# Bias row and recurrent term copied into PSUM by ScalarE instead of added by matmuls

**Trace summary.** The page is one execution under the profiler, slowest core; times in us unless marked ns, Lnnn a source line. Parts: engine busy times, 40 slices in busy tenths (PEclk is TensorE's granted clock), DMA queues, the critical chain, the costliest instruction groups (busy, mean ns, idle before and its releaser), DMA issues.

```text
span 3465.0 us, 82201 instructions; the slowest of 8 cores (3457.2 to 3465.0 us)
## 1 busy us (share of the span) xinstructions
PE 3342.7 (96%) x26788; PEld 2445.0 (71%) x26788; DVE 1950.9 (56%) x5205; ACT 1399.7 (40%) x3350; POOL 424.7 (12%) x382
## 2 busy tenths in 40 slices
PE   2899999999999999999999999999799999999997
PEld 1677777777777777777777777777487878878853
DVE  3555555555555555565565555554455555555458
ACT  0345445445445445444444544544422222222222
POOL 2211111111111111111111111110000000000013
PEclk8999999999999999999999999999899999999999
DMA  8866666666666666666657555551422222222348
GB/s 197 184 155 150 143 142 165 142 142 161 145 143 164 143 141 162 146 141 162 135 128 188 140 126 137 144 134 44 144 81 70 77 80 65 80 71 68 110 155 283
DMA packets 422373, 466.88 MB, mean 135 GB/s; under 512 B 315664, under 2 KB 348432, under 8 KB 411472
## 3 DMA queue, kind: packets, MB, share of 16 engines
q1 hardware_dynamic: 414864, 436.32, 47.8%
q0 software_dynamic: 6976, 25.17, 5.4%
q10 hardware_dynamic: 128, 0.13, 0.0%
HBM read 354.46 MB, written 75.63 MB: 124 GB/s over the span
## 4 chain that ended last, share of the span: by engine, by line
PE 91%; DVE 4%; DMA 2%; issue 2%; ACT 1%; SPq 1%; DVEq 0%; POOL 0%; ACTq 0%; POOLq 0%
PE PB L945 26%; PE PA L922 25%; PE PB L894 7%; PE PA L881 7%; PE PA L1006 6%; PE PA L990 5%; PE PA L934 3%; PE PB L963 3%; PE PB L1006 3%; PE PB L990 2%; PE PA L1055 1%; PE PB L1055 1%; DMA lnf<-lnb 1%; DVE cb L711 1%; SPq L260 0%
## 5 line engine op out<-in xcount | busy, mean ns | idle before, releaser
L818 ACT ACTIVATE ex<-PA 128x512 bf16<-128x512 f32 (+15 forms) x2048 | 799.7, 397 | 1181.5 <-PE PA L881 1176.6
L922 PE MATMUL PA<-lnf,wb 128*128 128x512 bf16 x4096 | 1047.2, 380 | 73.6 <-DMA lnf<-lnb 73.6
L945 PE MATMUL PB<-wb,lnf 128*128 128x256 bf16 x8192 | 1064.4, 273 | 0.2 <-DVE va L646 0.2
L945 PEld LDWEIGHTS PB<-wb,lnf 128*128 128x128 bf16 x8192 | 765.6, 98 | 78.8 <-issue 3.5
L922 PEld LDWEIGHTS PA<-lnf,wb 128*128 128x128 bf16 x4096 | 387.6, 98 | 374.3 <-issue 77.7
L646 DVE CAST va<-PB 128x256 bf16<-128x256 f32 x1024 | 435.1, 425 | 373.5 <-PE PB L945 358.7
L881 PE MATMUL PA<-qb,kf 128*128 128x512 bf16 (+15 forms) x2048 | 561.1, 280 | 3.2 <-ACT ex L818 2.8
L465 POOL TENSOR_SCALAR lnb<-xs,nm,rs 128x1024 bf16<-128x1024 f32 x256 | 306.3, 1197 | 1976.4 <-ACT rs L748 1976.4
L668 DVE TENSOR_TENSOR ex<-ex,mtab 128x64 bf16<-128x64 bf16 x1024 | 213.8, 209 | 485.4 <-ACT ex L818 479.3
L662 DVE CAST kf<-PA 128x512 bf16<-128x512 f32 x512 | 350.2, 684 | 169.1 <-PE PA L922 166.7
L894 PEld LDWEIGHTS PB<-ex,va 128*65 128x65 bf16 x4096 | 333.2, 112 | 146.7 <-issue 5.4
(11 more groups left out here) (131 smaller groups left out, 2997.1 us busy)
## 6 DMA issues: line engine op xcount, KB each, us to landing
xs<-xg SPq DMA_DIRECT2D x256, 512.0 KB, 5.0
wb<-wscr SPq DMA_DIRECT2D x60, 1536.0 KB, 7.9
xs<-xm SPq DMA_DIRECT2D x32, 512.0 KB, 3.9
x1d<-xs SPq DMA_DIRECT2D x32, 512.0 KB, 2.6
x1r<-x1d SPq DMA_DIRECT2D x32, 512.0 KB, 6.8
y<-x1r SPq DMA_DIRECT2D x32, 512.0 KB, 6.7
rbt<-rd SPq DMA_DIRECT2D x64, 128.0 KB, 4.3
ofd<-nrm SPq DMA_DIRECT2D x64, 128.0 KB, 6.5
```

What stands on the lines that cost most here:

```text
L818: sc.activation(sub3(ex[A % NEX], 512 * pl + vs, [256, 2], [1, 256 - vs]), sub3(SP2[pl], vs, [256, 2], [1, 256 - vs]), AF.Exp, scale=1.0 / ...
L922: mm = te.matmul(k_bank(u, k), wb[u % 2][:, 256 * dmc + 128 * hl:256 * dmc + 128 * (hl + 1)], lnf[b % 2][:, 2048 * dmc + 512 * g4:2048 * d ...
L945: mm = te.matmul(VP[G % 2], lnf[b % 2][:, 2048 * dmc + 128 * i:2048 * dmc + 128 * (i + 1)], wb[u % 2][:, 2048 + 256 * dmc:2048 + 256 * (dm ...
```

**Starting point.**

| | before |
|---|---|
| time, median of 3 runs | 3474.0 us |
| lowest, highest | 3471.5, 4060.6 us |
| span of the profiled execution (slowest core) | 3465.0 us |
| spans of the 8 cores | 3457.2 to 3465.0 us |
| TensorE busy | 3342.7 us (96%) |
| VectorE busy | 1950.9 us (56%) |
| ScalarE busy | 1399.7 us (40%) |
| mean granted TensorE clock | 0.989 to 0.990 |
| chain that ended last, by engine | PE 91%, DVE 4%, DMA 2%, issue 2%, ACT 1% |

**Task.**

```python
# x: (16, 2048, 1024) float32
att = causal_attention(layernorm(x))        # 16 heads of 64
x = x + layernorm(att @ w_u + b_u)

def ffn(x):                                 # x = layernorm(x): 16 steps of 2048 rows
    def step(c, xt):
        ft = sigmoid(xt @ wf.T + c @ uf.T + bf)
        it = sigmoid(xt @ wi.T + c @ ui.T + bi)
        gt = tanh(xt @ wc.T + c @ uc.T + bc)
        return ft * c + it * gt
    c_final = scan(step, c0, x)
    return tanh(einsum('tbo', x @ wo.T) + c_final @ uo.T + bo)

x = x + layernorm(ffn(layernorm(x)))
```

**Change tried.** A float32 copy of `b_u`, broadcast to 128 partitions (`buf32`), is loaded by one DMA after attention. ScalarE copies it into `PT[3]` ahead of each of the 29 tiles of the gate stage; the 16 matmuls then start with `start=False` and add upon it, and the 2 bias matmuls fall away. The three tiles at the end of attention stay as they were. In the last stage the recurrent term is held in float32 (`cuo`), and in bfloat16 (`cub`) for tiles 0 and 1, which keep their matmuls. Tiles 2 and 3 add upon the PSUM tiles in which the term was computed. From tile 4 on, ScalarE copies `cuo` into the PSUM tile right after the tanh that frees it.

```diff
--- before.py
+++ after.py
@@ -153,7 +153,9 @@
     l2b = lnb[0:2]
     bu_row = at("bu_row", 1024, BF16, o_lnb + 4096)
     bo_row = at("bo_row", 1024, BF16, o_lnb + 6144)
-    cuo = [at(f"cuo{i}", 1024, BF16, o_avs + 2048 * i) for i in range(2)]
+    buf32 = at("buf32", 1024, F32, o_avs + 4096)
+    cuo = [at(f"cuo{i}", 1024, F32, o_avs + 4096 * i) for i in range(2)]
+    cub = [at(f"cub{i}", 1024, BF16, o_qb + 2048 * i) for i in range(2)]
     hs = [at(f"hs{i}", 1024, F32, o_lnf1 + 4096 * i) for i in range(8)]
     x1r = [at(f"x1r{i}", 1024, F32, o_lnf0 + 4096 * i) for i in range(8)]
     l2f = [l2[3], l2[2], l2[1], l2[0]] + l2x + oft
@@ -231,6 +233,9 @@
         s_cuo = sem("s_cuo")
         s_cuoe = sem("s_cuoe")
         s_wo = sem("s_wo")
+        s_bf = sem("s_bf")
+        s_seed = sem("s_seed")
+        s_hseed = sem("s_hseed")
         s_h = sem("s_h")
         s_frs = sem("s_frs")
         s_fl = [sem(f"s_fl{i}") for i in range(8)]
@@ -401,6 +406,9 @@
                         store_l2(w // 2 - 1)
 
 
+            sp.wait_ge(s_nst, 16 * 64)
+            sp.dma_start(out=buf32, in_=bass.AP(bu_d.tensor, bu_d.offset, [[0, 128], [1, 1024]])
+                         ).then_inc(s_bf, 16)
             for t in range(NT):
                 for m in range(8):
                     w = UPRE + 2 * t + (m >= 5)
@@ -839,7 +847,13 @@
                         shift_x(w)
                     if 1 <= w <= UPRE and r == 2:
                         l2_rs(w - 1)
+            def seed_u(w):
+                sc.wait_ge(s_x1, w)
+                sc.copy(PT[3], buf32).then_inc(s_seed, 1)
+
             sc.wait_ge(s_small, 48)
+            sc.wait_ge(s_bf, 16)
+            seed_u(UPRE)
             for t in range(NT):
                 for m in range(8):
                     n = 8 * t + m
@@ -857,8 +871,12 @@
                                   bias=bgate[:, 16 + m:17 + m]).then_inc(s_gact, 1)
                     if m in (1, 5) and w < NU:
                         shift_x(w)
+                    if m in (3, 6) and UPRE + 2 * t + (1 if m == 3 else 2) < NU:
+                        seed_u(UPRE + 2 * t + (1 if m == 3 else 2))
+            sc.wait_ge(s_c, NF)
             for st in range(2):
                 sc.wait_ge(s_cuo, st + 1)
+                sc.copy(cub[st], PT[2 + st])
                 sc.copy(cuo[st], PT[2 + st]).then_inc(s_cuoe, 1)
 
             for f in range(NU):
@@ -866,6 +884,11 @@
                 if f >= 8:
                     sc.wait_ge(s_y, f - 7)
                 sc.activation(hs[f % 8], PT[f % 4], AF.Tanh).then_inc(s_h, 1)
+                if f + 4 < NU:
+                    if f < 2:
+                        sc.wait_ge(s_cuoe, 2)
+                    sc.wait_ge(s_h, f + 1)
+                    sc.copy(PT[f % 4], cuo[f % 2]).then_inc(s_hseed, 1)
 
         @blk.tensor
         def _(te):
@@ -956,15 +979,20 @@
                         te.wait_ge(s_brow, 32)
                         te.wait_ge(s_vev, KVS)
                         te.wait_ge(s_kev, KVS // 2)
+                    elif w < UPRE:
+                        te.wait_ge(s_x1, w)
                     else:
-                        te.wait_ge(s_x1, w)
+                        te.wait_ge(s_seed, w - UPRE + 1)
                 for dc in range(dc0, dc1):
                     for j in range(2):
-                        te.matmul(PT[3][:, 512 * j:512 * (j + 1)],
-                                  oft[t % 2][:, 256 * dc + 128 * st:256 * dc + 128 * (st + 1)],
-                                  W["wu"][:, 1024 * dc + 512 * j:1024 * dc + 512 * (j + 1)],
-                                  start=(dc == 0), stop=False, skip_group_check=True)
-                if dc1 == 8:
+                        mm = te.matmul(PT[3][:, 512 * j:512 * (j + 1)],
+                                       oft[t % 2][:, 256 * dc + 128 * st:256 * dc + 128 * (st + 1)],
+                                       W["wu"][:, 1024 * dc + 512 * j:1024 * dc + 512 * (j + 1)],
+                                       start=(dc == 0 and w < UPRE), stop=(dc == 7 and w >= UPRE),
+                                       skip_group_check=True)
+                if dc1 == 8 and w >= UPRE:
+                    mm.then_inc(s_u, 1)
+                elif dc1 == 8:
                     for j in range(2):
                         mm = te.matmul(PT[3][:, 512 * j:512 * (j + 1)], ones1[0:1, :],
                                        bu_row[0:1, 512 * j:512 * (j + 1)],
@@ -1048,21 +1076,26 @@
                 if f == 0:
                     te.wait_ge(s_wl["wo"], 32)
                     te.wait_ge(s_gact, NF)
+                if f in (2, 3):
+                    te.wait_ge(s_cuoe, f - 1)
                 if f >= 4:
-                    te.wait_ge(s_h, f - 3)
+                    te.wait_ge(s_hseed, f - 3)
                 for ic in range(8):
                     for h in range(2):
-                        te.matmul(PT[f % 4][:, 512 * h:512 * (h + 1)],
-                                  l2f[k % 8][:, 256 * ic + 128 * st:256 * ic + 128 * (st + 1)],
-                                  W["wo"][:, 1024 * ic + 512 * h:1024 * ic + 512 * (h + 1)],
-                                  start=(ic == 0), stop=False, skip_group_check=True)
+                        mm = te.matmul(PT[f % 4][:, 512 * h:512 * (h + 1)],
+                                       l2f[k % 8][:, 256 * ic + 128 * st:256 * ic + 128 * (st + 1)],
+                                       W["wo"][:, 1024 * ic + 512 * h:1024 * ic + 512 * (h + 1)],
+                                       start=(ic == 0 and f < 2), stop=(ic == 7 and f >= 2),
+                                       skip_group_check=True)
+                if f >= 2:
+                    mm.then_inc(s_wo, 1)
 
             def add_cuo(f):
                 st = f % 2
                 te.wait_ge(s_cuoe, 2)
                 for h in range(2):
                     mm = te.matmul(PT[f % 4][:, 512 * h:512 * (h + 1)], identb,
-                                   cuo[st][:, 512 * h:512 * (h + 1)],
+                                   cub[st][:, 512 * h:512 * (h + 1)],
                                    start=False, stop=True, skip_group_check=True)
                 mm.then_inc(s_wo, 1)
 
@@ -1087,7 +1120,6 @@
             add_cuo(1)
             for f in range(2, NU):
                 wo_tile(f)
-                add_cuo(f)
 
     return nc
 
```

**After the run.** About level: a run takes 0.4% less time than it did.

The change made the kernel 0.4% faster: the ratio of the times is 0.996, with a 95% interval of 0.9948 to 0.9972. The median after is 3457.7 us. Left out of the ratio are the executions in which one half of the chip ran at a lower granted clock (up to 4060.6 us before, 3727.0 us after); the four others before took 3469.7 to 3474.0 us, with a median of 3470.8 us, and the seven others after 3454.9 to 3459.8 us, with a median of 3457.4 us.

The account below looks back on a forecast made before the run. TensorE was taken to bound the kernel where the change acts; 3474 - 12.5 (gate stage) - 6 (projection) + 1 (second pair of copies) = 3456.5 us, predicted as 3457 us, range 3445 to 3470 us.

Parts of the forecast that it names:

- The price of a pair of matmuls in the gate stage: Gate stage, TensorE: each removed pair of 128x512-wide bias matmuls priced by throughput, 95 matmuls in 20 us, at about 0.43 us.
- The step that the copies of the bias cost nothing: Gate stage: ScalarE, three quarters idle, makes copies of about 1.0 us each early enough that TensorE loses nothing.
- the 12.5 us: Gate stage: gain from removing 29 bias pairs at 0.43 us each, expected to come through whole.
- The projection, forecast 6 - 1 = 5 us: Output projection: 6 us gained from removing 30 recurrent-term pairs, less 1 us for the second pair of copies.
- the 6 us: Output projection: about half of 12.9 us counted as gain, since VectorE and DMA have little room for faster tiles.
- The pause for the second pair of copies of the recurrent term: Output projection: these copies stand once in TensorE's way, adding 1 us.
- The rival: Gate stage: seeds ahead of gate functions delay the recurrence 1.2 us per tile, plus 35 us, 3496 us; no separate chance given.

**Which steps of the forecast failed, though the time came near it.**

The kernel before was taken at 3474.0 us, the time after forecast at 3457 us (17 us less), and it is 3457.7 us. Part of this agreement is luck. 3474.0 us was the highest of the four times before that enter the ratio; between the medians of those that enter it, 3470.8 and 3457.4 us, the gain is 13.4 us. And within it two large terms were wrong and cancelled: the removed bias matmuls were worth 6.1 us more than forecast, and the first copy of the bias, forecast to cost nothing, cost 6.4 us on the slowest core.

The main cause of the gain is that TensorE bounds the stage of the gates, where the bias matmuls stood in its chain one behind the other: without them the stage fell from 793.4 to 781.0 us, the mean of the cores, which is 12.4 of the 16.2 us that the two changed stages gave.

- **The price of a pair of matmuls in the gate stage, forecast 0.43 us, was 0.64 us: mis-sized.** It was taken from the throughput of matmuls on all 128 rows, 95 in 20 us (0.21 us each makes 0.42 us a pair, where 0.43 us was written). The bias pair works on a single row; the chain of the kernel before shows it at 0.53 us, with 0.11 us more on the block behind it (2.73 against 2.62 us). The other one-row bias pair of that kernel, between 128x512 matmuls in the last stage, cost 0.63 us as well, so it is the single row that is dear and not the neighbours. The removal was worth 29 x 0.64 = 18.6 us and not 12.5 us. In the output projection, where the pair was of full 128 rows, the chain before has 0.43 us, and there the price held. On the plain matmuls, 16 in 3.45 us is 0.216 us each; the Trainium skill, page "TensorE: Matmul & The Clock Gate", section "Wait — 56ns, not 53.3ns?", states 215.7 ns from start to start for 512 columns at 2.4 GHz, and the trace agrees.
- **The step that the copies of the bias cost nothing, because "each seed is issued a gate block or more ahead of the matmuls that need it", failed for the first of the 29.** Its source is loaded late, on a queue that first waits for GpSimd. TensorE stood idle for 4.73 us on the slowest core and did the tile in 5.30 us instead of 3.62 us, 6.4 us in all. The forecast had 0. So the 12.5 us did not "come through whole": the stage gave 18.6 - 6.4 = 12.2 us there. The 28 others were not waited for, as forecast.
- **The projection, forecast 6 - 1 = 5 us, gave 3.8 us on the mean of the cores and 1.9 us on the slowest one.** The direction was the one forecast, that what comes behind TensorE has little room for faster tiles, and the size was somewhat too large; the 6 us was a guess at about half of 12.9 us. TensorE finished its part 10.7 us sooner, but the tail behind its last matmul grew from 16.4 to 23.3 us. VectorE's own waits for ScalarE's tanh, the first aside, were only 9.6 us in the whole stage before (3.6 us after): from them it could gain 9.6 us at most, and it gained 6.0 us. On the slowest core it then waited 4.8 us more for GpSimd, which waited for loads of the residual input that were held up behind the stores of the results (6.7 to 9.1 us each), waited 1.3 us longer ahead of its first tile, and was 2.0 us faster in its residual instructions: 1.9 us in all. The pause for the second pair of copies of the recurrent term, forecast at 1 us, cost 2.4 us of TensorE's time: 0.9 us of wait and 1.5 us of slower matmuls after it.
- **Parts that were not forecast: where the gate stage begins, and the last stores.** The slowest core after began it at 2520.9 us and the slowest before at 2517.7 us. The code ahead is the same, and the cores of one execution differ by more than this, so it is taken as a difference between executions. One trace of each kernel can't prove that. From VectorE's last instruction to the end of the span it took 1.9 us more (5.0 against 3.1 us, the mean of the cores).

On core 1 (gate stage begun at 2517.3 us before, 2520.9 us after) the terms add up to what the trace has: 12.3 us from the gate stage, plus 1.9 us from projection and tail, minus 3.5 us for the later start is 10.7 us, and VectorE's last instruction ended at 3461.7 us before and 3451.1 us after, 10.6 us sooner.

The rival, that the copies stand in ScalarE's queue ahead of the gate functions and delay the recurrence, by which the time would be 3496 us, is refuted by the trace: TensorE's waits for the state, from 2700 us to the end, were 3.5 + 1.6 = 5.1 us before and are 3.3 + 1.7 = 5.0 us after.

**What stays open.** How much of the projection's limit is VectorE's own work and how much the loop of stores and loads is not separated: the busy share and the waits of VectorE speak for the first, the chain that ended last for the second, and no kernel with less of either was run. The loads of `x1r` may be late because the DMA engines are nearly full (0.87 to 0.93 of their time from 3340 to 3420 us) or because the load queue waits for old stores in order (its waits for stores were 60.3 us before on core 7 and 69.2 us after on core 1); a run with more buffers for the results, and one without the loads, would separate the two, and neither was made. That the 6.4 us at the gate stage's start would come back with an earlier load, or with bias matmuls kept for that one tile, is arithmetic on one trace. The two halves of the change were not timed apart.

**What to carry to other kernels.**

Price a matmul that is to be removed from rows of its own shape, by the distance from what stands ahead of it to what follows: a pair on one row cost 0.64 us here where a pair on 128 rows cost 0.43 us. When a matmul is replaced by a copy, look for the first copy: 28 of 29 were free, and the first, whose source was loaded on a busy queue, cost a third of the 18.6 us that the removal was worth in that stage. Where the engine behind TensorE has only a few microseconds of waits in a stage, faster matmuls can give little more than those waits, and the rest turns into a longer tail; and look for the loop of stores and loads that comes next. Compare a forecast with the gain, and not only with the time: the time before has its own spread.

**What the hardware showed that was not expected.**

- Two matmuls on a single row cost 0.63 to 0.64 us, in both places where the kernel before has them, and two on 128 rows 0.43 us, all 512 columns wide.
- After a pause of TensorE the tile that followed ran slower by more than the pause explains. After 4.73 us of idling 16 matmuls took 5.30 us instead of 3.62 us, at a mean granted clock of 0.67 (core 1 after, 2531.0 to 2536.1 us). After 2.16 us of idling four took 1.66 us from start to start, 0.42 us each, at a granted clock of 0.50 (3319.9 to 3321.5 us), which is the lower of the two levels (1.2 GHz); the same four after 1.25 us of idling took 0.86 us at 1.00 (core 1 before, 3327.7 to 3328.5 us).
- The same VectorE instruction, the residual (128x1024), took 1.26 to 1.29 us alone, and with GpSimd's shift beside it 1.69 to 2.09 us in 13 cases (core 1 after; 2.09 us at 3439.08 us, with GpSimd's two shifts from 3437.84 us for 2.25 us) and 1.29 us in one. The Trainium skill, page "GPSIMD Engine Reference", section "1. Specifications", states that the two engines share SBUF interfaces and contend when a VectorE instruction has two SBUF inputs; the residual has two, and the trace agrees. So in the projection VectorE's load depends on GpSimd's timing as well: its residuals took 51.2 us in sum before and 49.2 us after.
